# First expert layer split into segments of 6 and 10 token blocks in place of 4 and 12

### What is the reference?

```python
def _L0_ffn_ref(residual, W_router, W_gate, b_gate, W_up, b_up, W_out, b_out):   # D=128, M=256, E=8, TOP_K=2
    router_logits = jnp.einsum('bsd,de->bse', residual, W_router)
    router_probs = jax.nn.softmax(router_logits, axis=-1)
    top_k_probs, top_k_idx = jax.lax.top_k(router_probs, TOP_K)
    top_k_probs = top_k_probs / (jnp.sum(top_k_probs, -1, keepdims=True) + 1e-08)
    one_hot = jax.nn.one_hot(top_k_idx, E, dtype=residual.dtype)
    expert_weights = jnp.einsum('bsk,bske->bse', top_k_probs, one_hot)
    gate = jax.nn.silu(jnp.einsum('bsd,edm->ebsm', residual, W_gate) + b_gate[:, None, None, :])
    up = jnp.einsum('bsd,edm->ebsm', residual, W_up) + b_up[:, None, None, :]
    expert_out = jnp.einsum('ebsm,emd->ebsd', gate * up, W_out) + b_out[:, None, None, :]
    return jnp.einsum('bse,ebsd->bsd', expert_weights, expert_out)
...
x = x + 0.5 * _L0_ffn_ref(_layernorm(x), ...)
x = x + _L0_attn_ref(_layernorm(x), ...)     # 16 heads of 64, causal window of 128, relative bias
x = x + 0.5 * _L0_ffn_ref(_layernorm(x), ...)
```

### What was edited?

The first layer's segments become 6 and 10 blocks (19 and 27 tiles, 10 and 14 pairs; in all 46 tiles and 24 pairs, as before). The two routing rounds of the first layer are cut at the same place. Routing of the first segment now takes blocks of the second group of four, so the transposes and the copy of that group are placed ahead of it on TensorE and ScalarE. The first gathers and combines are placed at slightly other pairs; the gathers for blocks 4 and 5 read from the first segment's results.

```diff
-SEGS = ((0, 4, 0), (4, 12, 1), (0, 8, 1), (8, 4, 0), (12, 4, 2))
+SEGS = ((0, 6, 0), (6, 10, 1), (0, 8, 1), (8, 4, 0), (12, 4, 2))
-BUF_TILES = (15, 31, 15)
+BUF_TILES = (19, 27, 15)
-ROUNDS = [(0, 0, 4), (0, 4, 12)] + [(1, 4 * k, 4) for k in range(4)]
+ROUNDS = [(0, 0, 6), (0, 6, 10)] + [(1, 4 * k, 4) for k in range(4)]
...
             def gather_next(g, i):
                 b = 4 * g + 4 + i // 2
+                r = 0 if b < SEGS[1][0] else 1
                 pool.wait_ge(comb, b - NBLK + 1)
                 pool.wait_ge(misc_full, USE["t", g] + 1)
-                gather_one(1, b, i % 2)
+                gather_one(r, b, i % 2)
...
             for i in range(8):
-                pool.wait_ge(gu_full, T0[1] + 5 + 2 * i)
+                pool.wait_ge(gu_full, T0[1] + 5 + (3 * i + 1) // 2)
                 gather_one(0, i // 2, i % 2)
...
             normalise("x1")
+            x_route(1)
             normalise("x2")
-            x_route(1)
             route_exp(0)
...
-                if m in (14, 16, 18, 20):
-                    combine(0, (m - 14) // 2)
+                if m in (16, 17, 19, 20):
+                    combine(0, (16, 17, 19, 20).index(m))
...
-                pe.wait_ge(xT_done, (b + nb) // 4)
-                for t in range(nb):
+                pe.wait_ge(xT_done, (b + nb + 3) // 4)
+                for t in range(b, b + nb):
...
             x_turn(0)
+            x_turn(1)
             pe.wait_ge(rt_ready, 1)
             route_first(0)
-            x_turn(1)
             fold_gu(0)
```

More of the change, by code:

```diff
@@ L281, in route_bufs @@
         def route_bufs(j):
-            if j != 1:
+            if j >= 2:
                 return lg[:, :, :], dl[:, :, :], ex[:, :, :], gt, eq, rank[:, :, :], ew[:, :, :], mx[:, :], se[:, :], s2[:, :], den[:, :], rden[:, :]
[L285 to L288, removed]
+            nb = ROUNDS[j][2]
+            g4 = [rt_pro[:, 640 * i:640 * i + 64 * nb].rearrange("p (t a b) -> p t a b", t=nb, a=E) for i in range(2)]
+            small = [rt_pro[:, 1280 + 80 * i:1280 + 80 * i + E * nb].rearrange("p (t e) -> p t e", t=nb) for i in range(4)]
+            rank_ = rt_pro[:, 640:640 + E * nb].rearrange("p (t e) -> p t e", t=nb)
+            tiny = [rt_pro[:, 1600 + 10 * i:1600 + 10 * i + nb] for i in range(5)]
             return (small[0], small[1], small[2], g4[0], g4[1], rank_, small[3], *tiny)
@@ L296, in macaron @@
                        sb(f"cumin{i}", [P, E]), sb(f"tef{i}", [P, nt]), sb(f"tec{i}", [P, nt]))
-                      for i, (nb, nt) in enumerate(((NBLK, NT[0]), (MAXB, MAXT)))]
+                      for i, (nb, nt) in enumerate(((SEGS[0][1], NT[0]), (MAXB, MAXT)))]
         idx = sb("idx", [P, 2, NB_ALL], U32)
@@ L302, in sel_at @@
         def sel_at(f, b):
-            return (sel1, b + (b >= 4)) if f == 0 else (sel2, b + (b >= 8) + (b >= 12))
+            return (sel1, b + (b >= SEGS[1][0])) if f == 0 else (sel2, b + (b >= 8) + (b >= 12))
         raw_gu = qt[:, :, :].rearrange("p a b -> p (a b)").rearrange("p (e a m) -> p e a m", e=E, a=2)
@@ L1426, in route_first @@
                 f, b, nb = ROUNDS[j]
-                pe.wait_ge(xT_done, (b + nb) // 4)
-                for t in range(nb):
-                    o = bank[6 + j][:, E * t:E * t + E]
-                    ins = mm(o, xt_pro[(b + t) // 4][:, P * (t % 4):P * (t % 4) + P], rt_s[:, :], start=True, stop=True)
+                pe.wait_ge(xT_done, (b + nb + 3) // 4)
+                for t in range(b, b + nb):
+                    o = bank[6 + j][:, E * (t - b):E * (t - b) + E]
+                    ins = mm(o, xt_pro[t // 4][:, P * (t % 4):P * (t % 4) + P], rt_s[:, :], start=True, stop=True)
                 ins.then_inc(routed, 1)
```

### What did one profiled run look like?

One profiled execution on the slowest core, in us unless ns is written; L12 is line 12 of the kernel. 1 busy time (PEld: TensorE's weight loads), 2 busy tenths in 40 slices (PEclk: granted clock), 3 DMA queues, 4 the chain that ended last, 5 costly groups with the idle time before them and its releaser, 6 DMA issues.

```text
span 584.4 us, 16238 instructions
## 1 busy us (share of the span) xinstructions
PE 500.1 (86%) x5369; PEld 395.1 (68%) x5369; DVE 407.9 (70%) x1599; ACT 354.7 (61%) x1060; POOL 274.2 (47%) x350
## 2 busy tenths in 40 slices
PE   3868479998999999999799998899989689999960
PEld 2537378886667777677676677676767578788850
DVE  5878446875687755788844878865876858866962
ACT  4445246664587755788645787546876447566630
POOL 7464606411076740576520775411877342127715
PEclk9859779999999999999999999999999989999985
DMA  8654256313687604787306777016875113234432
GB/s 272 212 193 124 63 160 185 89 50 109 164 212 190 188 12 84 197 217 184 75 9 159 201 188 191 18 41 168 219 208 155 50 35 91 79 107 126 124 99 72
DMA packets 113616, 77.75 MB, mean 133 GB/s; under 512 B 9664, under 2 KB 110048, under 8 KB 113536
## 3 DMA queue, kind: packets, MB, share of 16 engines
q1 hardware_dynamic: 109440, 68.32, 43.2%
q0 software_dynamic: 4096, 8.40, 5.3%
HBM read 42.58 MB, written 34.11 MB: 131 GB/s over the span
## 4 chain that ended last, share of the span: by engine, by line
PE 48%; DVE 21%; issue 12%; POOL 9%; ACT 6%; DMA 3%; SPq 0%; POOLq 0%; DVEq 0%; ACTq 0%
PE bank L1676 6%; POOL xs L570 5%; PE av_banks L1667 4%; PE bank L1639 4%; DVE work L1267 3%; ACT work L891 3%; PE bank L1395 3%; DVE work L1239 3%; PE bank L1502 3%; PE bank L1487 3%; PE bank L1490 3%; PE bank L1397 2%; PE bank L1488 2%; PE bank L1396 2%; PE av_banks L1525 2%
## 5 line engine op out<-in xcount | busy, mean ns | idle before, releaser
L635 POOL TENSOR_TENSOR work<-work,rsum 128x384 f32<-128x384 f32 x128 | 103.7, 828 | 150.6 <-DVE rsum L1243 149.7
L891 ACT ACTIVATE work<-work,nmx 128x192 f32<-128x192 f32 x256 | 113.5, 445 | 27.0 <-DVE nmx L1267 22.6
L1239 DVE COPY work<-bank 128x384 f32<-128x384 f32 x128 | 69.2, 547 | 30.9 <-PE bank L1639 30.0
L595 POOL DMA_INDIRECT wide<-ys,idx x64 | 62.0, 970 | 55.1 <-DMA ys<-work 36.6
L1267 DVE CUSTOM_DVE_ANT_0 work<-bank,wide 128x192 f32<-128x192 f32 x256 | 76.0, 352 | 15.6 <-issue 13.3
L1667 PEld LDWEIGHTS av_banks<-work,vt 64*64 64x64 f32 x2048 | 55.7, 132 | 45.1 <-DVE work L1239 23.4
L1667 PE MATMUL av_banks<-work,vt 64*64 64x128 f32 (+1 forms) x2048 | 71.9, 255 | 13.6 <-DVE work L1239 9.9
L1639 PE MATMUL bank<-ident,work 128*128 128x128 f32 x384 | 59.5, 282 | 6.7 <-POOL work L635 4.7
L777 ACT ACTIVATE work<-bank 128x256 f32<-128x256 f32 x99 | 38.0, 384 | 28.8 <-PE bank L1490 24.8
L570 POOL DMA_INDIRECT xs<-xn,idx x32 | 31.8, 993 | 49.2 <-PE bank L1490 30.1
L1630 PE MATMUL bank<-kt,qt 64*64 64x192 f32 x1024 | 53.9, 325 | 0.9 <-DVE qt L1186 0.9
(11 more groups left out here) (244 smaller groups left out, 1221.3 us busy)
## 6 DMA issues: line engine op xcount, KB each, us to landing
wide<-skew SPq DMA_DIRECT2D x64, 384.0 KB, 4.5
skew<-es SPq DMA_DIRECT2D x128, 128.0 KB
es<-xs SPq DMA_DIRECT2D x47, 128.0 KB, 2.5
ys<-work SPq DMA_DIRECT2D x47, 128.0 KB
xs<-work SPq DMA_DIRECT2D x1, 1984.0 KB, 7.6
xs<-work SPq DMA_DIRECT2D x2, 960.0 KB, 5.9
skew<-kt SPq DMA_DIRECT2D x4, 384.0 KB, 2.9
x<-in_L_attn_X SPq DMA_DIRECT2D x4, 256.0 KB, 4.4
```

Source lines behind the costliest of these rows:

```text
L595: nc.gpsimd.indirect_dma_start(out=dst, out_offset=None, in_=ys[SEGS[r][2]], in_offset=bass.IndirectOffsetOnAxis(ap=idx[:, k, b:b + 1], ax ...
L635: nc.gpsimd.tensor_tensor(pn_s[p % 4].rearrange("p (h c) -> p h c", h=2), ex_s[p % 4].rearrange("p (h c) -> p h c", h=2), ri, ALU.mult).th ...
L891: nc.scalar.activation(ex_s[n // 2 % 4][:, WIN * (i % 2):WIN * (i % 2) + WIN], lg_s[n % 8], ACT.Exp, bias=nmx[:, n:n + 1], scale=-1.0, acc ...
L1239: v.tensor_copy(pt_s[p % 4], ptb[p % 2][:, 0:2 * WIN]).then_inc(pt_done, 1)
```

### How fast was the old version?

| what | value |
|---|---|
| median of three runs | 589.04 us (586.50 to 590.24) |
| the profiled execution's own time | 586.59 us |
| span of its trace | 584.4 us |
| PE / DVE / ACT / POOL busy | 500.1 / 407.9 / 354.7 / 274.2 us |
| mean granted TensorE clock | 0.954 |
| chain that ended last, by engine | PE 48%, DVE 21%, issue 12%, POOL 9%, ACT 6%, DMA 3% |

### What was predicted before the run?

The prediction took GpSimd's row of 32 scatters as the bound up to 76 us. Its terms, -6.1 + 3.9 - 1.9 = -4.1 us, gave 585.2 us, between 581.8 and 589.0.

### Did it help?

Change in run time: -0.61%.

The changed kernel takes 585.75 us, the median of 36 runs, against 589.74 us for the kernel before in as many runs beside it. The ratio is 0.9939, with a 95% interval of 0.9921 to 0.9957: 3.6 us faster, between 2.5 and 4.7 (the two medians alone lie 4.0 us apart).

A forecast was written before the change was run, and what follows sets the result against it.

The forecast's parts named there:

- GpSimd's scatters bound the kernel before up to 76 us, and TensorE waits: First expert layer: GpSimd's 32 scatters, from 20.9 us, were taken as the bound; TensorE idles 11.61 us until 76.27 us.
- Two pairs leave the stretch behind the last scatter, -6.1 us: First expert layer: four tiles, two pairs, move from behind the last scatter to the stretch where TensorE waits, -6.1 us.
- Segment 0 starts near 47.6 us and ends close to 80, so that the idle time nearly vanishes: Segment 0 waits for 12 scatters in place of 8; its 10 pairs take about 32 us; the 11.61 us idle nearly vanishes.
- The whole row of scatters moves by 3.9 us, and with it the start of segment 1, to 80.2 us: Later routing (some 2.6 us) and wider small steps (about 1.3 us) shift first and last scatter alike, +3.9 us.
- the case in which a part of the gain goes: If segment 0 runs past 80 us, TensorE bounds the stretch and part of the gain goes; no size given.
- The restart at a granted clock of 0.50 goes, -1.9 us: Start of segment 1: TensorE's half-clock restart after idling lasted 3.8 us and cost about half; it nearly vanishes, -1.9 us.

### Why the time fell, and where the prediction was right and wrong

The main cause: the kernel before let TensorE stand idle for 11.61 us between the two segments of the first expert layer, until the last of 32 scatters had landed and the first rows were loaded. With segments of 6 and 10 blocks four tiles (two pairs, 6.6 us) are worked through in that time. The layer's last pair then starts at 122.37 us in place of 126.45, 4.08 us earlier, and the time fell by 3.6 us (ratio 0.9939, 0.9921 to 0.9957). A later first pair (46.11 us in place of 38.63, 7.5 us) is the price: from first to last pair the changed kernel takes 76.3 us in place of 87.8, 11.6 us less, and 11.6 - 7.5 = 4.1. The trace is one execution each: in four executions of kernels with segments of 4 and 12, whose first scatter started at 20.7 to 21.0 us, the last one started anywhere from 71.1 to 73.3 us, so the 4.08 us are good to a microsecond or two, and the size of the gain is what the runs say. "Small loads" in the table are SyncE's loads of the weights and tables of the attention's relative bias, which stand between the row loads of the first pairs. The first pairs of the two segments, the last pair of the layer, and the measured ratio against the kernel before:

| kernel | segment 0 starts, us | segment 1 starts | last pair | ratio |
|---|---|---|---|---|
| before, 4 and 12 blocks | 38.63 | 76.27 | 126.45 | 1 |
| changed, 6 and 10 | 46.11 | 80.51 | 122.37 | 0.9939 |
| 8 and 8 | 53.94 | 92.88 | 132.29 | 1.0093 |
| before, transposes and copy reordered as in the change | 41.20 | 76.76 | 127.53 | 1.0037 |
| before, 46 extra matmuls in the idle stretch | 38.68 | 77.97 | 125.93 | 0.9980 |
| before, 37 extra matmuls | 38.70 | 77.78 | 127.53 | 1.0008 |
| changed, small loads issued early | 47.08 | 79.13 | 120.88 | 0.9886 |
| before, small loads issued early | 38.69 | 75.32 | 125.68 | 1.0028 |

- *GpSimd's scatters bound the kernel before up to 76 us, and TensorE waits.* Right. With the small loads issued early in the kernel before, a wait of 1.45 us in segment 0 went, TensorE finished the segment sooner, and the time didn't fall (1.0028, 0.9997 to 1.0059).
- *Two pairs leave the stretch behind the last scatter, -6.1 us.* Right: first to last pair of segment 1 are 13 steps in place of 15. A step takes 3.26 us in both kernels, not the 3.06 that three steps had given, so it is -6.6 us.
- *Segment 0 starts near 47.6 us and ends close to 80, so that the idle time nearly vanishes.* The end is right, with luck in it: segment 0 started at 46.11 us, 1.5 us sooner than forecast, and its 10 pairs took 34.4 us in place of 32, so the next segment followed at 80.51 us with no idle time. The pairs took longer as TensorE waited 1.97 us for rows behind SyncE's small loads and then ran at half clock for some 3 us; with those loads issued early they took 32.1 us.
- *The whole row of scatters moves by 3.9 us, and with it the start of segment 1, to 80.2 us.* The start came out (80.51 us), but this step missed, and that the two agree is luck. The first scatter moved by 4.1 us, the last by only 1.4 us (71.9 to 73.3; 72.7 in the changed kernel with the small loads early), where the forecast made it 75.8: in the kernel before there were four pauses of 2.8 to 4.5 us between scatter starts, in the changed one three, of 2.8, 4.2 and 4.6 us. What holds segment 1 until 80.51 us is TensorE, still busy with segment 0; its rows had landed near 79.8 us. The prediction had the two level and named this as the case in which a part of the gain goes. The run with 8 and 8 blocks shows that from there on TensorE bounds: with its first pair 7.8 us later than in the changed kernel the last is 9.9 us later, and the time is 9.1 us longer. A wait of 2.78 us for VectorE, whose combines fell beside GpSimd's work there, is in that, so not all of it is the later start. With the small loads early in the changed kernel, the wait of 1.97 us in segment 0 went and the last pair moved ahead by 1.5 us; against the changed kernel alone, the runs don't resolve it.
- *The restart at a granted clock of 0.50 goes, -1.9 us.* The size came out where the prediction put it: the first step of segment 1 took 2.78 us in place of 4.53, -1.75 us. Extra matmuls, whose results nothing reads, kept the granted clock at 1.00 in the kernel before and shortened that step as much (2.50 us with 46 of them, 2.84 with 37). But the time didn't fall beyond its interval (0.9980, 0.9941 to 1.0019, and 1.0008, 0.9975 to 1.0041): the 46 outlasted the idle time by 1.2 us, and behind the 37 TensorE waited for the third pair's rows, so that only 0.4 us were left at the last pair. The changed kernel shows no such wait; whether the term by itself shortens the whole kernel no run isolates. And the low clock moved rather than went: behind the 1.97 us wait in segment 0 the changed kernel shows it too (68 to 71 us).

```profile
68.00:71.00 3.00, 3.00 (x13) 2.74 (x13) 1.29 (x4) 0.73 (x2) 2.13 (x3) 0.52 0.47 115
71.00:74.00 3.00, 3.00 (x22) 2.75 (x21) 2.83 (x10) 1.89 (x5) 2.39 (x3) 1.00 0.51 133
```

Those are two stretches of the changed kernel: 13 matmuls in 3 us at a granted clock of 0.52, 22 at 1.00. The 0.50 is the lower of TensorE's two levels, 1.2 GHz against 2.4. The Trainium skill ("TensorE: Matmul & The Clock Gate", Part 1: The HAM clock gate) says that the clock is halved by default and that activity releases it; the traces agree, with 0.50 behind 11.61 us without matmuls and 1.00 where extra matmuls filled that time.

The sum of the prediction was -6.1 + 3.9 - 1.9 = -4.1 us; the trace has -6.57 + 4.24 - 1.75 = -4.08 at the end of the layer, and the runs -3.6. The 4.24 isn't the scatters' shift that the 3.9 stood for: it is set by the end of TensorE's own segment 0.

### What carries over to other kernels?

When an engine waits for a producer that works in batches, the first batch should be just so large that the engine is done with it when the next is ready. Compute both ends for each size: here 4 blocks left 11.6 us idle, 6 left none, and with 8 the engine started so late that the kernel took 5.5 us longer than with 4. Once the idle time is gone, waits that were free can become costs (1.4 us at the start of segment 1 here, by the trace; the runs don't resolve it): look again at every small stall of the first batch.

### What did the runs show of the hardware?

Most scatters take 0.96 us of GpSimd, with 0.30 us to the next, and the row has pauses of 2.8 us and more between starts: in the kernel before after 7, 8, 7 and 7 scatters, in the changed one after 7, 12 and 7. The pauses vary among the five kernels with segments of 4 and 12, 2.9 to 5.7 us for the third of their four, and with them the end of the row. Between these two kernels the start moved by 4.1 us and the end by 1.4; what ends a pause, and how much of a later start reaches the end in general, the traces don't show.

In the run with 8 and 8 blocks, two-input operations of VectorE over data in SBUF took far longer beside GpSimd's work. Timeline, VectorE and then GpSimd:

```profile
111.43 2.04 DVE L1167 SCALAR_TENSOR_TENSOR x<-wide,wab,x 128x128 f32<-128x128 f32 x1
113.51 0.35 DVE L1169 SCALAR_TENSOR_TENSOR x<-wide,wab,x 128x128 f32<-128x128 f32 x1
```

```profile
111.03 0.97 POOL L596 DMA_INDIRECT wide<-ys,idx  x1 [0.16 <-issue]
112.00 1.31 POOL L673 TENSOR_TENSOR qkv_lo<-vt,qkv_hi 128x512 fp32r<-128x512 f32 x1
```

The first took 2.04 us and ended 0.16 us after GpSimd's subtraction (L673); the second, of the same shape, took 0.35, beside an indirect copy alone. Two more long ones of that run, of 1.90 and 1.97 us, lie over such subtractions too. The Trainium skill ("GPSIMD Engine Reference", Specifications) says that GpSimd shares its SBUF interfaces with VectorE and that they contend where an instruction of VectorE has two SBUF inputs; this trace agrees, with the long one lying over GpSimd's subtraction. In the changed kernel the longest of these combines took 0.75 us: it caught only the last 0.6 us of a subtraction.
